# Packing the attention's value rows into two full contractions ahead of the output product

**Profile.** One profiled execution on the slowest core, in us unless ns is written; L12 is line 12 of the kernel. 1 busy time (PEld: TensorE's weight loads), 2 busy tenths in 40 slices (PEclk: granted clock), 3 DMA queues, 4 the chain that ended last, 5 costly groups with the idle time before them and its releaser, 6 DMA issues.

```text
span 2902.5 us, 36212 instructions
## 1 busy us (share of the span) xinstructions
PE 2611.1 (90%) x12092; PEld 1604.7 (55%) x12092; DVE 2107.1 (73%) x3834; ACT 1296.2 (45%) x2304; POOL 317.4 (11%) x184
## 2 busy tenths in 40 slices
PE   3699998999989999899999287888899999999898
PEld 3576876877777778677877222323323324334326
DVE  3788877788867888778885588678787766766733
ACT  0133333333333333423334166565576665665771
POOL 2696002000020000200000100000100000000000
PEclk7799999999999999999999689999999999999999
DMA  8000403001020010200001443333222212212201
GB/s 263 10 15 4 146 12 117 4 7 41 11 95 27 7 41 11 92 29 7 4 1 59 141 138 95 90 106 81 69 78 56 65 33 56 65 33 56 49 1 31
DMA packets 127752, 162.93 MB, mean 56 GB/s; under 512 B 40024, under 2 KB 101212, under 8 KB 126304
## 3 DMA queue, kind: packets, MB, share of 16 engines
q1 hardware_dynamic: 127104, 160.64, 19.0%
q0 software_dynamic: 512, 0.53, 0.1%
HBM read 104.51 MB, written 60.56 MB: 57 GB/s over the span
## 4 chain that ended last, share of the span: by engine, by line
PE 73%; DVE 18%; ACT 3%; issue 3%; DMA 2%; SPq 1%; POOL 0%; DVEq 0%; ACTq 0%; POOLq 0%
PE ps L1149 8%; PE ps L1122 6%; PE ps L1165 6%; DVE nmp L1721 4%; DVE nm L1721 4%; PE ps L925 3%; PE ps L910 3%; PE ps L914 3%; PE ps L926 3%; PE ps L912 3%; PE ps L927 3%; PE ps L879 3%; PE ps L913 3%; PE ps L911 3%; PE ps L929 3%
## 5 line engine op out<-in xcount | busy, mean ns | idle before, releaser
L1356 ACT ACTIVATE pe<-ps 128x512 f32<-128x512 f32 x1088 | 587.1, 600 | 306.1 <-PE ps L1165 301.8
L1721 DVE TENSOR_REDUCE nmp<-ps 128x1 f32<-128x401 f32 x1024 | 510.9, 566 | 224.6 <-PE ps L1122 224.1
L1224 ACT ACTIVATE pt<-ps 128x512 f32<-128x512 f32 x416 | 248.8, 598 | 874.0 <-PE ps L914 818.6
L1122 PE MATMUL ps<-ks,qs 96*128 96x401 bf16 (+1 forms) x1280 | 419.6, 357 | 83.7 <-DVE nm L1721 35.7
L1165 PE MATMUL ps<-qs,ks 104*128 104x512 bf16 x1088 | 411.9, 391 | 38.4 <-ACT pe L1356 36.4
L1515 DVE TENSOR_TENSOR acc<-acc,pt 128x512 f32<-128x512 f32 x384 | 273.9, 713 | 209.7 <-ACT ph L1225 202.6
L1122 PEld LDWEIGHTS ps<-ks,qs 96*128 96x128 bf16 x1280 | 125.5, 98 | 372.1 <-DVE nmp L1721 202.8
L1517 DVE TENSOR_TENSOR pl<-pt,ph 128x512 fp32r<-128x512 f32 x416 | 295.2, 710 | 0.0
L1457 DVE TENSOR_REDUCE nmp<-ps 128x1 f32<-128x402 f32 x512 | 271.7, 567 | 26.6 <-PE ps L855 25.8
L1165 PEld LDWEIGHTS ps<-qs,ks 104*128 104x128 bf16 x1088 | 103.9, 98 | 259.5 <-ACT pe L1356 168.7
L1225 ACT ACTIVATE ph<-ps 128x512 fp32r<-128x512 f32 x416 | 246.3, 592 | 0.0
(11 more groups left out here) (224 smaller groups left out, 4044.8 us busy)
## 6 DMA issues: line engine op xcount, KB each, us to landing
ks<-stack_kx SPq DMA_DIRECT2D x64, 364.0 KB, 6.7
stack_kx<-stk SPq DMA_DIRECT2D x48, 416.0 KB
abuf<-scr_a SPq DMA_DIRECT2D x32, 256.0 KB, 2.6
rB<-rden_d SPq DMA_DIRECT2D x32, 256.0 KB, 4.5
ks<-stack_k SPq DMA_DIRECT2D x64, 112.0 KB, 4.3
vc<-values_x SPq DMA_DIRECT2D x16, 416.0 KB, 8.9
stack_q<-stg SPq DMA_DIRECT2D x48, 128.0 KB
stack_k<-stg SPq DMA_DIRECT2D x48, 128.0 KB
```

Source lines behind the costliest of these rows:

```text
L1122: pe.matmul(bank(CHUNK_BANKS[slot % CHUNK_DEPTH], kn), qs[0:MROW, u % QSLOTS, i, span(P * q, P)], keys(u, i, MROW, k0, kn), start=True, st ...
L1356: sc.activation(pe1[:, n % 8, :], ps[:, SCORE_BANKS[n % SCORE_DEPTH], :], ACT.Exp) \
L1721: dve.tensor_reduce(dst, ps[:, o, 0:m], AX.X, ALU.max, negate=True).then_inc(s["c_free"], 1)
```

**Starting point.**

| what | value |
|---|---|
| time, median of 3 runs | 2914.37 us (2905.79 to 2914.79) |
| the profiled execution | 2904.2 us, span 2902.5 us |
| TensorE busy | 2611.1 us (90%) |
| VectorE busy | 2107.1 us (73%) |
| ScalarE busy | 1296.2 us (45%) |
| GpSimd busy | 317.4 us (11%) |
| moved by DMA | 162.93 MB, mean 56 GB/s |

**Reference program.**

```python
def cross_attn(x, ctx, qw, kw, vw, ow, ob):          # 16 heads of 16
    ...
    attn = softmax(sim, axis=-1)
    out = einsum("bhij,bjhd->bihd", attn, v).reshape(Bq, Nq, 256)
    return linear(out, ow, ob)

x = cross_attn(layernorm(x), layernorm(x), q1, k1, v1, o1, o1_b) + x     # 512 keys
x = cross_attn(layernorm(x), ctx, q2, k2, v2, o2, o2_b) + x              # 1601 keys
x = geglu_ff(layernorm(x), ff1, ff1_b, ff2, ff2_b) + x
```

**Patch.** The 16 value rows of each head are stored to DRAM by four transfers per attention, and loaded back by one as `onp`: two full contractions of 128 value rows, without the denominator rows. The reciprocals are spread over the same layout by eight transfers in place of four, half as many bytes. GpSimd multiplies `onp`, half the elements of before, and the output product has two contractions in place of four. The output weights are loaded in their natural layout and quantised in place, so their zero fill and GpSimd's transfers that spread them are gone. `on` has one buffer in place of two: ScalarE waits, before it copies the values of the next attention, until those of the last have been stored.

```diff
-        wo1, wo2 = (place(n, [P, NG, D], F32) for n in ("wo1", "wo2"))
+        wo1, wo2 = (place(n, [P, 2, D], F32) for n in ("wo1", "wo2"))
...
-        on = [place(f"on{p}", [P, NG, NQ], F32) for p in range(2)]
-        rB = place("rB", [P, NG, NQ], F32)
+        on = place("on", [P, NG, NQ], F32)
+        onp, rB = place("onp", [P, 2, NQ], F32), place("rB", [P, 2, NQ], F32)
...
+        on_d = dram("on_d", (2 * NB, NG, G, DH1, NQ), F32)
...
             def denominators(a):
 
                 sp.wait_ge(s["pv_free"], NG * (a + 1))
-                sp.dma_start(den_d[a], on[a % 2][DH1::2 * DH1, :, :].rearrange("h g n -> h (g n)")) \
+                sp.dma_start(den_d[a], on[DH1::2 * DH1, :, :].rearrange("h g n -> h (g n)")) \
                   .then_inc(s["den_stored"], 16)
+                for i in range(G):
+                    sp.dma_start(on_d[a][:, i].rearrange("g r n -> r g n"), on[span(2 * DH1 * i, DH1), :, :]) \
+                      .then_inc(s["on_stored"], 16)
                 sp.wait_ge(s["den_stored"], 16 * (a + 1))
                 sp.dma_start(den[:], den_d[a].rearrange("h (p n) -> (h p) n", n=G * NG * NQ // P)) \
                   .then_inc(s["den_loaded"], 16)
 
+            def pack(a):
+
+                if a:
+                    b, st = (a - 1) % NB, "bc"[(a - 1) // NB]
+                    sp.wait_ge(s["side_full"], SIDE_INDEX[b, f"{st}.o1"] + 1)
+                sp.wait_ge(s["on_stored"], 16 * G * (a + 1))
+                sp.dma_start(onp[:], on_d[a].rearrange("(k e) h r n -> (e h r) k n", e=2)).then_inc(s["onp_loaded"], 16)
+
             def reciprocals(a):
+                if a:
+                    sp.wait_ge(s["on_ready"], a)
...
-                for h in range(G):
-                    sp.dma_start(rB[span(2 * DH1 * h, 2 * DH1), :, :].rearrange("p g n -> p (g n)"),
-                                 rden_d[a][h:h + 1, :].to_broadcast((2 * DH1, NG * NQ))).then_inc(s["rb_loaded"], 16)
+                for e in range(2):
+                    for h in range(G):
+                        src = rden_d[a][h:h + 1, :].rearrange("o (k e n) -> o e k n", e=2, n=NQ)[:, e]
+                        sp.dma_start(rB[span(DH1 * (G * e + h), DH1), :, :], src.to_broadcast((DH1, 2, NQ))) \
+                          .then_inc(s["rb_loaded"], 16)
...
-            pool.memset(wo1[:], 0.0)
-            then(pool.memset(wo2[:], 0.0))
...
-                if i == 5:
-
-                    for raw, dst in zip(ro, (wo1, wo2)):
-                        for h in range(G):
-                            for odd in range(2):
-                                pool.dma_start(dst[span(32 * h, DH1), odd::2, :],
-                                               raw[span(64 * odd + DH1 * h, DH1), :, :]).then_inc(s["wo_loaded"], 16)
...
-                pool.wait_ge(s["rb_loaded"], 16 * G * (a + 1))
-                pool.tensor_tensor(on[a % 2][:], on[a % 2][:], rB[:], ALU.mult).then_inc(s["on_ready"], 1)
+                pool.wait_ge(s["onp_loaded"], 16 * (a + 1))
+                pool.wait_ge(s["rb_loaded"], 16 * 2 * G * (a + 1))
+                pool.tensor_tensor(onp[:], onp[:], rB[:], ALU.mult).then_inc(s["on_ready"], 1)
...
-                    for g in range(NG):
-                        mm = pe.matmul(ps[:, o, span(D * q, D)], on[a % 2][:, g, span(P * (2 * half + q), P)], w[:, g, :],
-                                       start=(g == 0), stop=(g == NG - 1))
+                    for k in range(2):
+                        mm = pe.matmul(ps[:, o, span(D * q, D)], onp[:, k, span(P * (2 * half + q), P)], w[:, k, :],
+                                       start=(k == 0), stop=(k == 1))
...
-                if a >= 2:
-                    b, st = (a - 2) % NB, "bc"[(a - 2) // NB]
-                    for half in range(2):
-                        sc.wait_ge(s["side_full"], SIDE_INDEX[b, f"{st}.o{half}"] + 1)
+                if a:
+                    sc.wait_ge(s["den_stored"], 16 * a)
+                    sc.wait_ge(s["on_stored"], 16 * G * a)
                 sc.wait_ge(s["pv1_done"], GRP0[u + 1])
-                sc.activation(on[a % 2][:, u % NG, :], ps[:, VALUE_BANK, :], ACT.Copy).then_inc(s["pv_free"], 1)
+                sc.activation(on[:, u % NG, :], ps[:, VALUE_BANK, :], ACT.Copy).then_inc(s["pv_free"], 1)
```

More of the change, by code:

```diff
@@ L260, in program @@
         R3 = region(13312)
-        rk, rv, *ro = (place(n, [P, 2, D], F32, R3 + 2048 * i) for i, n in enumerate(("rk", "rv", "ro0", "ro1")))
+        rk, rv = (place(n, [P, 2, D], F32, R3 + 2048 * i) for i, n in enumerate(("rk", "rv")))
         qtmp = place("qtmp", [P, 1024], F32, R3 + 8192)
@@ L300, in program @@
         names = """settled su_evac su_mm consts_loaded w_loaded a_stored0 a_stored1 su_loaded0 su_loaded1
-            ident_ready pool_step range_part range_done quant_done wo_loaded pads_ready rows_ready
+            ident_ready pool_step range_part range_done quant_done pads_ready rows_ready
             raw_loaded cn_loaded cn_ready xt_loaded x_loaded a_loaded0 a_loaded1 ctx_hi ctx_lo ctx_mask keys_ready
@@ L307, in program @@
             w1_full c_free m1_ready m1_full m1_rows qk1_done exp1_done pv1_done pv_free vg_ready vc_loaded
-            den_stored den_loaded rec1_done rden_stored rb_loaded on_ready gelu_done out_stored""".split()
+            on_stored onp_loaded den_stored den_loaded rec1_done rden_stored rb_loaded on_ready gelu_done out_stored""".split()
         s = {n: sem(n) for n in names}
@@ L319, in flat @@
             return w[:].rearrange("p k n -> p (k n)")
-        weights = [*(flat(raw) for raw, _ in squares), flat(ro[0]), flat(ro[1]),
+        weights = [*(flat(raw) for raw, _ in squares), flat(wo1), flat(wo2),
                    rk[:, 0, :], rk[0:DB, 1, :], rv[:, 0, :], rv[0:DB, 1, :], *(raw[:] for raw, _ in ff1), flat(w2)]
@@ L401, in load_l1_weights @@
             def load_l1_weights():
-                for dst, src in (*zip((raw for raw, _ in squares), ("q1", "k1", "v1", "q2")), (ro[0], "o1"), (ro[1], "o2"),
+                for dst, src in (*zip((raw for raw, _ in squares), ("q1", "k1", "v1", "q2")), (wo1, "o1"), (wo2, "o2"),
                                  (w2, "ff2")):
@@ L626, in _ @@
                         if REC_AT[a] == now:
+                            pack(a)
                             reciprocals(a)
@@ L631, in _ @@
             denominators(2 * NB - 1)
+            pack(2 * NB - 1)
             reciprocals(2 * NB - 1)
@@ L741, in _ @@
             then(pool.tensor_scalar(ff1b[:, 0:FC], ff1b[:, 0:FC], qd[:, 1, STEP_FF1:STEP_FF1 + 1], None, ALU.mult))
-            pool.wait_ge(s["wo_loaded"], 16 * 16)
             pool.drain().then_inc(s["quant_done"], 1)
```

**Effect.** New time over old: 0.9872, so faster.

The changed kernel takes 2875.7 us (median of 3, 2871.03 to 2876.34) against 2914.37 us, a ratio of 0.9872 with a 95% interval of 0.984 to 0.9904. The profiled executions stand 33.2 us apart (2904.2 and 2871.03 us, the spans 33.5 us).

The account below looks back on a forecast made before the run. TensorE was taken as the limit in cross attention, with no clear limit in self attention; 14.3 us (cross), 5.4 us (self) and 3.6 us (tail) sum to 23.3 us, taking 2914.4 to about 2891 us, range 2880 to 2904 us.

Parts of the forecast that it names:

- Cross tiles: Cross attention: eight of the 16 output product halves lose 1.79 us each and give all of it, 14.3 us.
- Self tiles: Self attention: six output product halves give only half of the TensorE time they save, 5.4 us.
- The tail: Tail: two output product halves give 3.6 us; added issues, store and load eat the gains of GpSimd and the reciprocals.
- The added store and load: Tail: a store and a load of half a megabyte each, 2.6 us apiece, partly behind one another.
- the spread: Tail: spreading the reciprocals, 5.25 us for 1 MB before, should give some 2.6 us.
- The weights' shorter preparation: Preparation of the output weights: its shortening should stay hidden and adds nothing to the forecast sum.
- The rival that ScalarE's wait for the stores makes the kernel slower: Seven attentions: 5 us waits for queued stores cost 35 us against 23 us, about 2926 us; chance of slower 0.05.

**Why the time fell, and where the prediction was wrong.**

The main cause is TensorE's time: the output product of the second stage's attentions has two contractions per output in place of four, and its 16 halves stand in TensorE's order between the other products, with little beside them. With the product made twice in the changed kernel, so that the number of matmuls alone is as before, the 31 intervals between ScalarE's copies of value rows, one copy per unit, took 1130.06 us, against 1132.34 us before and 1103.38 us in the change; with two of the four contractions left out of the kernel before, and nothing else changed, they took 1104.90 us. Packing, a half as long GpSimd product (4.52 to 2.35 us) and ScalarE's changed waits add 1.5 us there at most. The prediction had this mechanism, but had three of its steps wrong, two too low and one too high, so that their errors partly cancelled.

The prediction summed 14.3 us for the eight halves among the cross tiles, 5.4 us for the six among the self tiles, and 3.6 us for the two in the tail, and took everything else as hidden or balanced.

- Cross tiles, all of the saved time: right. A half fell from 3.72 to 1.99 us, and the intervals that hold these eight halves lost 14.0 us. The whole cross stretch lost 17.3 us. Of the rest, 2.5 us lie in the last interval, which holds no output product: there TensorE's granted clock was 0.90 in the trace of before (32.76 us) and 1.00 after (30.22 us). A kernel with half the product and the weights' transfers put back had 0.95 and 31.40 us there, so this part isn't a fixed gain of the change.
- Self tiles, half of the saved time, because TensorE and VectorE were each busy some 80%: this step failed. The stretch lost 11.6 us, all that six halves save at 1.73 us each (10.4 us) and some more: one interval with a single half lost 3.16 us, as its granted clock was 0.91 in both traces with the whole product and 1.00 in all four with half of it. A mean busy share of 80% on two engines that wait for each other was no slack, and the 130 us that showed it, from 1690 us on, hold none of the six halves; the first starts at 1825.6 us. In the 24.24 us of the six halves VectorE was busy for 1.90 us, in the first two for nothing (kernel before; stretch, us, then busy us of TensorE, its weight loads, VectorE, ScalarE and GpSimd, granted clock, DMA share, GB/s):

```profile
1825.57:1830.98 5.41, 5.41 (x17) 4.33 (x18) 0.00 (x0) 0.61 (x1) 0.00 (x0) 0.68 0.00 0
1841.04:1844.76 3.72, 3.72 (x17) 3.15 (x18) 0.00 (x0) 0.61 (x1) 0.00 (x0) 1.00 0.08 28
```

  The chain of waits in the kernel before passes through both (start us, us, what):

```profile
1821.18 3.68 DVE nm L1721 x6
1824.86 0.67 DVE sr L1675
...
1825.57 5.41 PE ps L1056 x16
...
1831.45 3.08 DVE nm L1721 x5
...
1841.04 3.72 PE ps L1056 x16
```

and in the kernel after:

```profile
1815.83 3.68 DVE nm L1729 x6
1819.50 0.67 DVE sr L1683
...
1820.22 3.59 PE ps L1065 x8
...
1824.28 3.08 DVE nm L1729 x5
...
1833.84 1.99 PE ps L1065 x8
```

  VectorE's maxima (L1721) come right behind the product, since TensorE makes nothing for them while it lasts. On this chain the product held 4.3% of the 1,402 us from 1500 us to the end, 60 us, which is all 16 halves: the row to weigh was this one, not the busy shares. The interval with these two halves fell from 28.84 to 25.29 us; with the product made twice it was 28.75 us, and with two of the four contractions left out of the kernel before 25.27 us.
- The tail, a gain of 3.6 us, with the added transfers balanced by a shorter GpSimd product and spread of the reciprocals: this step failed by 4.4 us. The time from the last copy of value rows to the end grew by 0.8 us, from 72.05 to 72.84 us. The added store and load, put at 2.6 us each, took 5.9 and 3.7 us, the load behind the store; the spread, put at 2.6 us less, fell from 6.5 us to 5.3 us from its first issue to its last landing, as the 5.25 us that were taken for the whole of it are those of the last of its four transfers. Nine transfers more are issued in the tail. The timeline of the kernel before there (start us, us, and in brackets the idle time before and what ended it):

```profile
2831.12 0.56 SPq L582 DMA_DIRECT2D den_d<-on  x1
...
2833.31 0.35 SPq L585 DMA_DIRECT2D den<-den_d  x1
2834.96 0.55 DVE L1712 RECIPROCAL rdn<-den 128x64 f32<-128x64 f32 x1 [1.75 <-DMA den<-den_d]
...
2836.14 0.50 PE L1035 MATMUL ps<-xhi,w 128*128 128x512 f32 x1 [1.07 <-DVE act L1704]
```

and of the kernel after:

```profile
2796.83 0.56 SPq L583 DMA_DIRECT2D den_d<-on  x1
...
2797.43 2.79 SPq L586 DMA_DIRECT2D on_d<-on  x4
...
2800.27 0.83 SPq L589 DMA_DIRECT2D den<-den_d  x1
...
2803.59 0.55 DVE L1720 RECIPROCAL rdn<-den 128x64 f32<-128x64 f32 x1 [4.66 <-DMA den<-den_d]
...
2804.76 0.80 PE L1044 MATMUL ps<-xhi,w 128*128 128x512 f32 x1 [3.98 <-DVE act L1712]
```

  Four stores of value rows are issued one after the other, 2.79 us, and the load of the denominators behind them takes 3.30 us, in place of 1.62 us. VectorE waits 4.66 us in place of 1.75 us ahead of the products it owes TensorE; TensorE then stands 3.98 us in place of 1.07 us, and its next 12 products start 0.43 us apart in place of 0.23 us, at a granted clock of 0.52 in these 5.4 us, nearly all at the lower of its two levels (1.2 of 2.4 GHz). Its feed-forward product ends 22.2 us behind the last copy, in place of 16.8 us. With the last attention's stores moved behind that load, this wait was back to 1.81 us, but the tail was 75.75 us: GpSimd's product then started 19.8 us behind the copy, against 16.6 us in the change and 13.2 us before, since eight spreads take 3.58 us to issue (four took 1.72 us) and the reciprocals queue behind the load of the rows. So in one order of the stores TensorE's feed-forward product comes late, in the other GpSimd's product.
- The weights' shorter preparation hidden, so worth nothing: this step failed too. The first copy of value rows comes 5.3 us earlier. Between the second and the fourth reciprocal of the first stage 5.5 us are gained; later gains and losses, of up to 1.7 us at a change of batch, nearly cancel. Without its zero fill and the transfers (8.3 us of issuing) GpSimd's quantisation ends at 256.7 us in place of 267.0 us. VectorE's operation that writes `pl` from `pt` and `ph`, in the kernel before, from 300 to 380 us, where GpSimd is busy for 0.26 us (ns min/median/max):

```profile
L1517 DVE TENSOR_TENSOR pl<-pt,ph x25: 673/684/686, 301.4 to 379.2; 128x512 fp32r<-128x512 f32 x25
```

and from 100 to 260 us, where GpSimd quantises:

```profile
L1517 DVE TENSOR_TENSOR pl<-pt,ph x42: 672/684/2854, 115.4 to 258.3; 128x512 fp32r<-128x512 f32 x42
```

  Between the second and the fourth reciprocal the chain of before passes through such long ones: one of 2.83 us ends 0.12 us before TensorE's sum, for which TensorE had stood 4.18 us. VectorE is busy there for 81.8 us before and 76.7 us in the change, against 67.7 us between the fifth and the seventh in either. The Trainium skill, "SBUF — State Buffer", section "Who interferes with whom", says that a VectorE instruction with two SBUF inputs contends with a GpSimd instruction that reads SBUF; the rows agree (0.69 us at most with GpSimd all but idle, up to 2.85 us beside it). With GpSimd's transfers put back into the change, the stretch from the second reciprocal to the fourth took 94.63 us, against 86.49 us in the change and 91.99 us before. A kernel with the change's code there took 89.76 us, so the gain of a single execution is partly chance; that the missing transfers shorten it fits these traces, and how much would show over many is left open.
- The rival that ScalarE's wait for the stores makes the kernel slower: it did not come about. ScalarE stood idle ahead of one of its 32 copies of value rows, for 1.3 us and for TensorE's value products, as before; its idle time at its exponentials fell from 306.1 to 275.7 us.

The sum of the profiled executions is thus 5.3 + 11.6 + 17.3 - 0.8 = 33.4 us, where 23.3 us were forecast; the steps on the self tiles and on the preparation were too low by 6.2 and 5.3 us, the tail too high by 4.4 us, the cross stretch too low by 3.0 us. The remaining 5 us of the 38.7 us come from medians of three: the 2914.4 us that the forecast started from lies 4 us above the median of 13 further executions, 2910.3 us.

**What to carry to other kernels.**

Side work that sat in one engine's order between two engines that wait for each other cost its full length here, though both showed 80% busy; look for its line in the chain of waits, and count it in full if all its instructions are there. Fewer contractions over rows that only multiply zeros were worth their full time there, even at the price of a round trip through DRAM, as the trip ended early; in the tail, where nothing covers it, each added issue and each transfer queued ahead of the one that is waited for counted.

**What had not been expected of the hardware.**

- Many intervals between two copies of value rows repeat closely in executions of different kernels with the same matmuls: 25.29, 25.27, 25.32 and 25.19 us in four kernels with half the product, 28.84 and 28.75 us in two with the whole. Of the 31 intervals 19 agree within 0.15 us in those four traces; the others part by up to 1.6 us, and in seven of these twelve the granted clock differs as well (16.93 us at 1.00, 18.52 us at 0.91).
- A transfer of 32 KB behind others in the queue took two to three times as long: the load of the denominators 3.30 us behind stores of 512 KB in place of 1.62 us, and the store of the reciprocals 4.65 us behind a load of 512 KB in place of 1.45 us.
- A stand of 4 us on TensorE cost more than itself: the twelve products behind it, at a granted clock of 0.52, took 5.42 us, against 3.01 us for the same twelve in the kernel before, at 1.00.
